# Expert biases in the two row halves, and a new order of tasks, in an attention and expert layer

**Profile.** One profiled execution on the slowest core, in us unless ns is written; L12 is line 12 of the kernel. 1 busy time (PEld: TensorE's weight loads), 2 busy tenths in 40 slices (PEclk: granted clock), 3 DMA queues, 4 the chain that ended last, 5 costly groups with the idle time before them and its releaser, 6 DMA issues.

```text
span 517.6 us, 8435 instructions
## 1 busy us (share of the span) xinstructions
PE 460.5 (89%) x2782; PEld 147.5 (29%) x2802; DVE 421.2 (81%) x914; ACT 335.8 (65%) x643; POOL 275.7 (53%) x417
## 2 busy tenths in 40 slices
PE   6489988999999989999999999998999999988773
PEld 5122222322233222322243223332232223222331
DVE  6899799979898988979797988988799978950365
ACT  3036788778677767777677677767676667776210
POOL 7659521380287167653678068654643167233773
PEclk9577999999999999999999999999999999999996
DMA  7301101200120002100220002100220000000000
GB/s 253 118 27 64 38 1 43 87 5 3 40 81 13 3 18 76 61 1 3 72 75 6 2 24 76 54 2 1 79 73 3 3 22 3 3 2 22 1 20 20
DMA packets 19491, 19.38 MB, mean 37 GB/s; under 512 B 3828, under 2 KB 17012, under 8 KB 19448
## 3 DMA queue, kind: packets, MB, share of 16 engines
q1 hardware_dynamic: 18648, 18.19, 10.6%
q10 hardware_dynamic: 800, 0.66, 0.4%
HBM read 3.23 MB, written 2.10 MB: 10 GB/s over the span
## 4 chain that ended last, share of the span: by engine, by line
PE 68%; ACT 12%; DVE 10%; POOL 5%; issue 5%; DMA 1%; DVEq 0%; POOLq 0%; ACTq 0%
PE pv_bank L860 22%; PE a_bank L836 17%; ACT probs L571 9%; PE d_bank L919 6%; DVE neg_max L637 5%; PE a_bank L919 5%; PE d_bank L847 5%; PE a_bank L886 3%; PE d_bank L915 2%; PE d_bank L890 2%; PE d_bank L906 1%; ACT qk_full L557 1%; PE d_bank L896 1%; PE a_bank L921 1%; PE a_bank L911 1%
## 5 line engine op out<-in xcount | busy, mean ns | idle before, releaser
L637 DVE TENSOR_REDUCE neg_max<-d_bank 128x1 f32<-128x512 f32 x512 | 326.4, 680 | 42.3 <-PE d_bank L847 40.9
L571 ACT ACTIVATE probs<-a_bank 128x512 f32<-128x512 f32 x512 | 275.1, 598 | 84.4 <-PE a_bank L836 83.8
L836 PE MATMUL a_bank<-q_rows,k_rows 64*128 64x512 bf16 x512 | 168.3, 388 | 25.0 <-ACT probs L571 8.5
L847 PE MATMUL d_bank<-k_rows,q_rows 64*128 64x512 bf16 x512 | 172.9, 395 | 9.8 <-DMA k_rows<-qk_parts 7.7
L860 PE MATMUL pv_bank<-probs,v_ones 128*32 128x512 f32 x1024 | 137.3, 608 | 0.0
L836 PEld LDWEIGHTS a_bank<-q_rows,k_rows 64*128 64x128 bf16 x512 | 38.3, 94 | 189.0 <-ACT probs L571 112.8
L419 POOL TENSOR_TENSOR max_parts<-neg_max,zeros 128x16 bf16<-128x16 f32 x32 | 7.0, 220 | 128.2 <-DVE neg_max L637 128.2
L445 POOL TENSOR_TENSOR prod<-prod,combine_w 128x512 f32<-128x512 f32 (+1 forms) x29 | 31.9, 1099 | 49.5 <-issue 47.3
L847 PEld LDWEIGHTS d_bank<-k_rows,q_rows 64*128 64x128 bf16 x512 | 38.2, 94 | 26.8 <-DVE neg_max L637 17.4
L919 PE MATMUL d_bank<-w_exp,xn_t 128*128 128x512 f32 x66 | 38.2, 663 | 5.1 <-DVE y L692 5.1
L675 DVE TENSOR_TENSOR prod<-d_bank,combine_w 128x512 f32<-128x512 f32 x27 | 18.6, 689 | 29.0 <-PE d_bank L921 14.2
(11 more groups left out here) (117 smaller groups left out, 457.5 us busy)
## 6 DMA issues: line engine op xcount, KB each, us to landing
q_rows<-qk_parts SPq DMA_DIRECT2D x96, 64.0 KB, 2.0
k_rows<-qk_parts SPq DMA_DIRECT2D x86, 64.0 KB, 2.1
x_all<-x SPq DMA_DIRECT2D x8, 256.0 KB, 5.6
layer_out<-y SPq DMA_DIRECT2D x8, 256.0 KB, 2.0
k_rows<-qk_parts ACTq DMA_DIRECT2D x10, 64.0 KB, 2.1
w_exp<-experts SPq DMA_DIRECT2D x1, 512.0 KB
q_rows<-max_rows SPq DMA_DIRECT2D x32, 16.0 KB
q_rows<-zero_rows SPq DMA_DIRECT2D x6, 64.0 KB
```

The lines of the kernel that those rows point to most:

```text
L571: act.activation(probs[:, a % NPROBS, :], a_tile("st", a)[:, :], ACT.Exp).then_inc(a_done, 1)
L637: V.reduce_max(neg_max[:, n % 2, t, c:c + 1], d_tile("s", u)[:, :], AX_X, negate=True)\
L836: T_.matmul(a_tile("st", a)[:, :], k_rows[b % 2][strip, pair, keys], q_rows[b % 2][strip, pair, :], start=True, stop=True).then_inc(a_fill ...
L847: T_.matmul(d_tile("s", u)[:, :], q_rows[b % 2][strip, pair, queries], k_rows[b % 2][strip, pair, :], start=True, stop=True).then_inc(d_fi ...
```

**Starting point.**

| | before |
|---|---|
| median of 3 runs | 519.14 us |
| profiled execution | 519.42 us |
| its span in the trace | 517.6 us |
| TensorE busy | 460.5 us (89%) |
| VectorE busy | 421.2 us (81%) |
| ScalarE busy | 335.8 us (65%) |
| GpSimd busy | 275.7 us (53%) |
| chain that ended last | TensorE 68%, ScalarE 12%, VectorE 10%, GpSimd 5% |
| mean granted clock of TensorE | 0.969 |

**Computes.**

```python
x = x + attn(layernorm(x))
h = layernorm(x)                                   # (4096, 128)
gate_probs = softmax(h @ gate_w.T + gate_b)
weights, selected = top_k(gate_probs, 2)
...                                                # null experts masked, weights normalised
expert_out = einsum('td,edh->teh', h, expert_w) + expert_b[None, :, :]
x = x + einsum('te,teh->th', combine_w, expert_out)
```

**Change tried.** The bias rows are kept twice as high and half as wide: the biases of half a lie in partitions 0 to 2, those of half b in 64 to 66, and so do the ones. For all batches but the last, both bias matmuls of a token tile are issued back to back, each on 64 rows, ahead of both expert products, which accumulate on them; both halves stand in the same slot. In the last batch each expert task issues its own 64-row bias matmul first. Most tasks move to slots whose number mod 4 is 1; the statistics, the gate and GpSimd's order move with them.

```diff
--- before.py
+++ after.py
@@ -26,7 +26,7 @@
 GATE_STEPS = 17
 MIX_STEPS = 5
 W_DMAS, LATE_DMAS = 3, 2
-POOL_SETUP = 7
+POOL_SETUP = 8
 LOADS = 12
 NA, ND = 3, 4
 NPROBS = 12
@@ -41,11 +41,11 @@
 
 
 TASKS = (
-    (1, "e1a", -2, "D"), (4, "e1b", -2, "A"), (6, "ctx1", -1, "D"), (9, "rows1", 0, "A"), (12, "ctx_t", -1, "A"),
-    (14, "v", 1, "D"), (16, "proj", -1, "D"), (20, "xn_t", 2, "A"), (21, "rows2", 0, "A"), (23, "q", 2, "A"),
-    (26, "xn2_t", -1, "A"), (27, "k", 2, "A"), (30, "logits", -1, "D"), (33, "e2a", -2, "D"), (36, "e2b", -2, "A"),
-    (38, "ctx0", 0, "D"), (41, "rows3", 0, "A"), (47, "e3a", -2, "D"), (51, "e3b", -2, "A"), (55, "rows0", 1, "A"),
-    (59, "e0a", -1, "D"), (63, "e0b", -1, "A"),
+    (5, "e1a", -2, "D"), (5, "e1b", -2, "A"), (7, "ctx1", -1, "D"), (9, "rows1", 0, "A"), (9, "ctx_t", -1, "A"),
+    (13, "proj", -1, "D"), (17, "v", 1, "D"), (21, "xn_t", 2, "A"), (21, "rows2", 0, "A"), (25, "q", 2, "A"),
+    (29, "k", 2, "A"), (31, "xn2_t", -1, "A"), (33, "logits", -1, "D"), (38, "e2a", -2, "D"), (38, "e2b", -2, "A"),
+    (41, "rows3", 0, "A"), (43, "ctx0", 0, "D"), (45, "e3a", -2, "D"), (45, "e3b", -2, "A"), (53, "rows0", 1, "A"),
+    (57, "e0a", -1, "D"), (57, "e0b", -1, "A"),
 )
 
 FIRST_BODY = {"xn_t": 42, "q": 45, "k": 48}
@@ -55,11 +55,11 @@
 LAST_BATCH = {"e1b": "e2a", "e2a": "e3a", "e2b": "e1b", "e3a": "e2b"}
 
 PV_AT = {1: 4, 0: 36}
-STATS_AT, AGGR_AT, VAR_AT = 7, 8, 9
-STATS2_AT, AGGR2_AT, VAR2_AT = 18, 19, 20
-GATE_AT, GATE_EXP_AT = 31, 34
-POOL_ORDER = ("split1", "biases", "x_bias", "mix1", "norm", "split2", "norm2", "qsplit", "ksplit", "split3", "split0",
-              "mix2", "mix3", "mix0")
+STATS_AT, AGGR_AT, VAR_AT = 3, 4, 5
+STATS2_AT, AGGR2_AT, VAR2_AT = 19, 20, 21
+GATE_AT, GATE_EXP_AT = 33, 35
+POOL_ORDER = ("split1", "mix1", "x_bias", "biases", "norm", "split2", "norm2", "ksplit", "split3", "mix2", "qsplit",
+              "split0", "mix3", "mix0")
 POOL_FIRST = ("split0", "qsplit", "ksplit")
 
 W_QK, W_V, W_O, W_GATE, W_END = 0, 2 * P, 3 * P, 4 * P, 4 * P + TOPW
@@ -145,7 +145,7 @@
         b_o_all = vec_all[:, V_BO:V_BG]
         gate_b_all = vec_all[:, V_BG:V_SCALES]
         scales = vec_all[:, V_SCALES:V_END]
-        eb_rows = sb("eb_rows", [P, NE * P], BF16)
+        eb_rows = sb("eb_rows", [P, NE // 2 * P], BF16)
         ones3 = sb("ones3", [P, P], BF16)
         qk_scale = sb("qk_scale", [P, 2])
         qk_bias_nat = sb("qk_bias_nat", [P, 2])
@@ -363,7 +363,9 @@
                     load_rows(sync, b, 1, 1)
                 if body == 0:
                     sync.wait_ge(eb_split, 5)
-                    sync.dma_start(eb_rows[0:3, :], eb_parts[:, :, :]).then_inc(eb_loaded, 16)
+                    for half in range(2):
+                        sync.dma_start(eb_rows[64 * half:64 * half + 3, :], eb_parts[:, :, 512 * half:512 * half + 512])\
+                            .then_inc(eb_loaded, 16)
                 if 0 <= body < B:
                     put_max_rows(body, 2)
                     put_max_rows(body, 3)
@@ -391,8 +393,10 @@
             for n in range(TOPW):
                 last = pool.memset(order[:, :, n:n + 1], float(TOPW - n))
             last.then_inc(pool_setup, 1)
-            pool.wait_ge(pool_setup, 4)
-            pool.memset(ones3[0:3, :], 1.0).then_inc(pool_setup, 1)
+            pool.wait_ge(pool_setup, 5)
+            for half in range(2):
+                pool.memset(ones3[64 * half:64 * half + 3, :], 1.0).then_inc(pool_setup, 1)
+            pool.wait_ge(pool_setup, 7)
             pool.memset(max_parts[:, :, :, :], 0.0)
             pool.memset(zero_rows[:, :].bitcast(F32), 0.0).then_inc(pool_setup, 1)
 
@@ -862,13 +866,30 @@
                                      start=beat % 8 == 0, stop=beat % 8 == 7)
                 last.then_inc(pv_done, 1)
 
+            def bank_free(b, name):
+
+                if (name, b) in a_at:
+                    wait(pe, a_done, a_at[name, b] - NA + 1)
+                    return a_tile(name, b), a_filled
+                wait(pe, d_done, d_at[name, b] - ND + 1)
+                return d_tile(name, b), d_filled
+
+            def expert_biases(b, name):
+
+                bank, _ = bank_free(b, name)
+                half = e_of(name)[1]
+                rows = slice(64 * half, 64 * half + 64)
+                T_.matmul(bank[:, :], ones3[rows, :], eb_rows[rows, :], start=True, stop=False)
+
             def task(b, name):
-                if (name, b) in a_at:
-                    bank, filled = a_tile(name, b), a_filled
-                    wait(pe, a_done, a_at[name, b] - NA + 1)
-                else:
-                    bank, filled = d_tile(name, b), d_filled
-                    wait(pe, d_done, d_at[name, b] - ND + 1)
+                if name[0] == "e":
+                    paired = b < B - 1
+                    if not paired:
+                        expert_biases(b, name)
+                    elif name[2] == "a":
+                        expert_biases(b, name)
+                        expert_biases(b, name[:2] + "b")
+                bank, filled = bank_free(b, name)
                 if name.startswith("rows"):
                     g = int(name[-1])
                     pe.wait_ge(max_split, 4 * (4 * b + g) + 4)
@@ -916,10 +937,8 @@
                                          start=True, stop=True)
                 else:
                     t, half = e_of(name)
-                    T_.matmul(bank[:, :], xn2_t[:, b % 2, P * t:P * t + P],
-                              w_exp[:, 512 * half:512 * half + 512], start=True, stop=False)
-                    last = T_.matmul(bank[:, :], ones3[:, :], eb_rows[:, 512 * half:512 * half + 512],
-                                     start=False, stop=True)
+                    last = T_.matmul(bank[:, :], xn2_t[:, b % 2, P * t:P * t + P],
+                                     w_exp[:, 512 * half:512 * half + 512], start=False, stop=True)
                 last.then_inc(filled, 1)
 
             pe.wait_ge(pool_setup, POOL_SETUP)
@@ -927,7 +946,7 @@
             for body in BODIES:
                 if body == 1:
                     pe.wait_ge(late_loaded, LATE_DMAS * 16)
-                    pe.wait_ge(eb_loaded, 16)
+                    pe.wait_ge(eb_loaded, 32)
                 for s in range(SLOTS):
                     if 0 <= body < B:
                         scores_t(SLOTS * body + s)
```

**Predicted.** TensorE was taken to bound the kernel. Pairing saves 11.5 us, empty slot groups cost 12 at worst, and smoother supply wins back half of that; about 5.5 us is kept, giving 513.5 us, range 505 to 522.

**Outcome.** Run time went down by 3.5%.

The changed kernel takes 501.42 us (median) where the kernel before takes 518.51 us in the same comparison: a ratio of 0.9653, 95% interval 0.9616 to 0.9691, some 17 us faster. One of its four runs took 2185.63 us, for a reason that nothing here shows, and is not in the ratio. The profiled run took 501.82 us with a span of 500.0 us.

What follows compares the result with a forecast made beforehand.

Steps and rivals of the forecast that it cites:

- Step 1: In the middle of the kernel TensorE sets the pace: busy 56.80 of 60 us, VectorE 51.26.
- Step 2: At each of 28 paired token tiles, TensorE spends 2.33 us instead of 2.74: 0.41 less, 11.5 in all.
- Step 3: In three groups of four slots a body without tasks, TensorE waits some 0.6 us, at worst 12 over seven bodies.
- Step 4: Tasks no longer right behind the products with the values smooth both other engines' supply, winning back half the waits.
- The way to the other side: Grouped tasks and early bank demand starve ScalarE and VectorE by 2 us a body: about 523 us; chance of slower 0.23.

Runs made afterwards that it cites:

- new tables: Kernel before with only the changed task slots, statistics and gate slots and GpSimd's order, each expert task keeping its 128-row bias matmul: 503.61 us, ratio 0.9684.

**Why the prediction was wrong.**

**The direction was right, the size was not.** Forecast were 513.5 us, between 505 and 522; measured were 501.42.

**The main cause.** The gain comes from the slots in which the tasks stand. With nothing but the task slots of the kernel before moved, each to a slot whose number mod 4 is 1, the kernel took 495.16 us against 521.27 in the same comparison. With the changed kernel's tasks moved right behind the values instead, and the gate following its logits, it took 529.70 us. Position works through waits: a product such as q behind the values makes one stretch of 2.05 us without scores. ScalarE had two exponentials left, 1.06 us, so it ran dry (1.13 us idle before it took q). Afterwards two or three pairs of scores, 0.23 us apart, fill the ring, and TensorE waits for ScalarE (0.71 us from one pair to the next, or 0.62). With q halfway, TensorE makes it in a stretch of 1.06 us of its own, two pairs of scores on either side of it, and ScalarE idled 0.57 us in two pieces.

Summed from the traces, for a steady body: where one pair of scores directly follows another, TensorE starts it later than the 0.225 us that it needs by 4.3 us in all before, 2.2 in the changed kernel, 0.7 with the slots alone moved and 8.7 with the tasks behind the values. VectorE's idle time is 7.8, 3.8, 4.6 and 8.2 us. The body lasts 57.75, 55.20, 54.35 and 59.29 us, in the same order as TensorE's waits. Fewer changes between 64-row and 128-row work are not the cause: TensorE leaves the scores 31 times a body before, 29 in the changed kernel, 32 with the slots alone moved and only 16 in the slowest of the four, with the tasks behind the values. In the kernel before the move of the slots also brought single tasks together in one slot, and some 1.5 of its 3.40 us a body come from groups of four slots in which no task had stood behind the values. How the gain divides between the two is open.

**Where the sum went wrong.** It booked 11.5 us for the pairing, took off 12 for the grouping and gave 6 back for the places: the new tables were to cost 6 us, and the pairing was to make the gain. Measured was the reverse. The new tables with the biases of before took off 16.4 us (503.61 against 520.02), the pairing some 2. That the change came out faster was forecast, but for a reason that carries almost none of it: as far as the direction goes, that was luck.

**Step 1, TensorE's work sets the pace: this failed.** It was read from TensorE's busy share, 56.80 of 60 us. That share counts a scores matmul with its full 0.39 us though the next pair can start after 0.22, so it hid the waits. The test is the run with the pairs but the tasks in the slots of before (only each half b moved beside its half a): TensorE had less to do and the kernel took 522.55 us, slower than before (ratio 1.0053, 1.0030 to 1.0075). TensorE is most of the chain that ended last (68% before, 73% after), but of a steady body's 57.75 us at least 4.3 were its waits between two pairs of scores. What counted was how evenly the scores reach the two engines that read them.

**Step 2, a pair saves 0.41 us: right for TensorE, wrong for the time.** On TensorE it is even more: an expert tile took 2 x (1.59 - 0.23) = 2.72 us beyond the scores in its slots before, and takes 2.44 - 0.23 = 2.21 now. Of these 0.51 us the pairing is 0.21 (2.65 to 2.44 us with only the biases changed) and the grouping in one slot 0.30, mostly for two changes less between 64-row and 128-row work. The forecast booked all of it as the pairing's, times 28, 11.5 us. With the new tables and the old biases the kernel took 503.61 us, so the pairing is worth some 2 us, which the intervals do not tell from nothing (ratios 0.9684 and 0.9653); its steady body is 0.22 us longer. Of the 0.84 us that four tiles should save, tiles 1 and 0 give 0.22 each. Tile 3 gives 0.11, which the next group of slots loses again, and at tile 2 in slot 38 the second bias waits for its bank, starts 0.42 us after the first, and the group gets 0.21 us longer.

The share that was put down to the change of 64-row and 128-row work holds: 0.31 us from a bias to a 128-row product against 0.21 to another 64-row matmul. The Trainium skill, TensorEngine Tiling (Array Packing), Key Properties, says that changing the tiling mode drains TensorE; the trace agrees, at about 0.1 us each way.

**Step 3, empty groups of slots cost 0.6 us each: a term mis-sized.** It took four maxima as 4 x 0.68 = 2.72 us. But 0.68 us is the length of one; in a run they overlap and start 0.60 us apart. VectorE's timeline in the changed kernel, over slots 60 to 63 and 0 to 3:

```profile
244.39 4.88 DVE L641 TENSOR_REDUCE neg_max<-d_bank 128x1 f32<-128x512 f32 x8 [0.24 <-PE d_bank L851]
```

Eight take 4.88 us, and these two groups took 2.39 us each, below the floor of 2.72. Against the forecast's 2.1 us of TensorE's work that is a wait of some 0.3 us, not 0.6. Only slots 48 to 51, behind the fullest group, took 2.80. But grouping is not free: the changed kernel with GpSimd's old order took 501.96 us and the kernel with single tasks halfway 495.16, in the same comparison. They differ in grouping, pairing, slots and the gate's place together, so the 6.8 us are not divided further.

**Step 4, tasks away from the values win back half of the loss, 6 us: the term that missed most.** It was named, but as a correction to a sum of TensorE's work. It is the effect itself: between the changed kernel and the same one with its tasks behind the values lie 28 us, 501.42 and 529.70.

**The way to the other side** (grouped tasks starve VectorE and ScalarE, 523 us) came close with the pairs in the slots of before: 522.55 us. There TensorE's waits grew by some 2 us a body, an estimate: the steady body is 0.50 us longer with some 1.6 us less of TensorE's work. VectorE's idle time did not grow, though (7.8 us a body before, 7.6 there). In the changed kernel the new slots outweighed it.

The Trainium skill, Perfetto Trace Analysis, Identifying the Most-Contended Engine, says that the busy share of matmuls is not a good measure of how close TensorE is to its roofline. The trace agrees: in the windows from 200 to 400 us TensorE is busy 188.91 us before and 184.85 with the tasks behind the values, 94% and 92%, while a steady body lasts 57.75 and 59.29 us.

**What to carry to other kernels.**

When an engine feeds two others through short rings of banks, place its other work so that no stretch without feeding is longer than the work that the ring still holds when the stretch begins. That is less than a full ring: before q it was two exponentials, 1.06 us, where the stretch was 2.05 us. Such a stretch costs twice, once as hunger and once as a full ring; a short task of some 0.5 us behind the values cost nothing. Try this before shortening the work: here the slots were worth about 26 us in the kernel before, and the pairing of the biases some 2.

A TensorE busy share near 95% doesn't say that its work bounds; compare the starts of successive matmuls with the shortest distance that the trace has for the same pair. The same holds for the engine on the other side: price a run of maxima by their starts, 0.60 us apart, and not by their length of 0.68.

**What the runs showed that was not expected.**

A bias on 64 rows that has no partner is worse than one on 128 rows: with the biases half as high but issued one by one the kernel took 509.83 us, against 503.61 with them on 128 rows. The second of a tile's two biases then stands between 128-row products and adds two changes of about 0.1 us; slot 5 takes 2.95 us instead of 2.65, and the last 0.1 us of this is not explained.

One fact of the slots surprised too: the simplest edit, moving single tasks only, beat the whole change, 495.16 us against about 501.
